# Alignment table in four skewed column segments, coded run ends, an unrolled walk, and the weights' low halves by TensorE

**Trace summary.** One profiled execution on the slowest core, in us unless ns is written; L12 is line 12 of the kernel. 1 busy time (PEld: TensorE's weight loads), 2 busy tenths in 40 slices (PEclk: granted clock), 3 DMA queues, 4 the chain that ended last, 5 costly groups with the idle time before them and its releaser, 6 DMA issues.

```text
span 975.5 us, 18738 instructions
## 1 busy us (share of the span) xinstructions
PE 607.9 (62%) x4878; PEld 535.9 (55%) x4879; DVE 742.2 (76%) x1929; ACT 440.5 (45%) x980; POOL 328.8 (34%) x292
## 2 busy tenths in 40 slices
PE   3777730000000000679921999999999999999994
PEld 3666630000000000568821889988888899889983
DVE  5999979997799779789971667776777667766762
ACT  3988853501502344765420544444444444444440
POOL 2466640000338904377773011221112111221122
PEclk9999975555555555555555999999999999999997
DMA  4654515333551810415666011111111111111100
GB/s 140 198 188 155 195 45 186 85 85 80 149 150 43 241 58 0 143 34 185 203 212 205 12 31 54 45 49 49 54 43 35 49 54 43 44 57 48 42 12 1
DMA packets 70688, 90.28 MB, mean 93 GB/s; under 512 B 6658, under 2 KB 63303, under 8 KB 70504
## 3 DMA queue, kind: packets, MB, share of 16 engines
q1 hardware_dynamic: 58520, 61.14, 22.0%
q0 software_dynamic: 6816, 16.92, 5.0%
q10 hardware_dynamic: 5296, 11.54, 3.5%
HBM read 61.43 MB, written 29.97 MB: 94 GB/s over the span
## 4 chain that ended last, share of the span: by engine, by line
PE 45%; DVE 8%; POOL 7%; issue 4%; ACT 1%; DMA 1%; DVEq 0%; POOLq 0%; SPq 0%; ACTq 0%
PE bank L1254 7%; PE bank L1256 7%; PE bank L1255 7%; PE bank L1273 7%; PE bank L1271 7%; PE bank L1272 7%; POOL sorted_rows L509 7%; DVE work L914 5%; PE bank L1238 2%; PE bank L1202 1%; DVE work L933 1%; DVE w_mem L893 0%; ACT w_mem L613 0%; DVEq L914 0%; POOL w_mem L498 0%
## 5 line engine op out<-in xcount | busy, mean ns | idle before, releaser
L694 ACT ACTIVATE work<-bank,b_s,relu_scale 128x256 f32<-128x256 f32 x312 | 159.1, 560 | 203.3 <-PE bank L1256 201.7
L518 POOL DMA_INDIRECT out<-work x78 | 86.8, 1113 | 355.5 <-DVE work L1117 343.4
L1254 PE MATMUL bank<-work,w_mem 128*128 128x256 f16 x624 | 171.3, 275 | 1.1 <-DVE work L1090 1.1
L1255 PE MATMUL bank<-work,w_mem 128*128 128x256 f16 x624 | 171.3, 275 | 0.0
L1256 PE MATMUL bank<-work,w_mem 128*128 128x256 f16 x624 | 171.3, 274 | 0.0
L1271 PE MATMUL bank<-w_mem 128*128 x624 | 170.1, 273 | 0.0
L1272 PE MATMUL bank<-w_mem 128*128 x624 | 170.1, 273 | 0.0
L1273 PE MATMUL bank<-w_mem 128*128 x624 | 170.1, 273 | 0.0
L1100 DVE CAST w_mem<-work 128x512 f16<-128x512 f32 x156 | 66.4, 425 | 117.2 <-ACT work L694 115.7
L1185 PE MATMUL bank<-ssq,ones_f 128*128 128x8 f32 x4 | 1.2, 372 | 218.5 <-ACT w_mem L598 175.3
L1185 PEld LDWEIGHTS bank<-ssq,ones_f 128*128 128x128 f32 x4 | 1.0, 310 | 218.8 <-ACT w_mem L598 175.4
(11 more groups left out here) (196 smaller groups left out, 1396.9 us busy)
## 6 DMA issues: line engine op xcount, KB each, us to landing
w_mem<-in_L_ffn_W ACTq DMA_DIRECT2D x11, 1024.0 KB, 6.4
work<-sorted_rows SPq DMA_DIRECT2D x39, 260.0 KB, 2.8
w_mem<-in_x SPq DMA_DIRECT2D x32, 256.0 KB, 3.0
work<-in_x SPq DMA_DIRECT2D x6, 1024.0 KB, 6.6
w_mem<-in_L_ffn_W SPq DMA_DIRECT2D x5, 1024.0 KB, 10.9
w_mem<-in_ctx SPq DMA_DIRECT2D x32, 77.0 KB
dist_rows<-w_mem SPq DMA_DIRECT2D x32, 77.0 KB
w_mem<-dist_rows SPq DMA_DIRECT2D x11, 224.0 KB, 3.7
```

Source lines behind the costliest of these rows:

```text
L518: gp.indirect_dma_start(out_rows, bass.IndirectOffsetOnAxis(ap=tile_in[:, q, t, C_ID:C_ID + 1].bitcast(I32), axis=0), y_o[:, q % OUTS, t, ...
L694: last = sc.activation(h_f[:, j, (c % 2) * TR:(c % 2 + 1) * TR], bank[1 + j][:, (c % 2) * TR:(c % 2 + 1) * TR], ACT.Relu, bias=b1_s[:, bas ...
L1254: te.matmul(to, hi, x_hi[:, u, d, :], start=(d == 0), stop=False)
L1255: te.matmul(to, hi, x_lo[:, u, d, :], start=False, stop=False)
```

**Timings so far.**

| what | us |
|---|---|
| time, median of three runs (lowest, highest) | 977.0 (975.55, 977.24) |
| profiled execution, span | 975.5 |
| distances, TensorE's last work of the stage | before 150 |
| last scan that codes the cells (chain of waits) | ends at 319.2 |
| walk (chain of waits) | 323.8 to 395 |
| TensorE's transposition of the path, start | 395.15 |
| first scatter of the move stage, start | 437.0 |
| last scatter landed, its DMA | 523.6 to 526.0 |
| first matmul of the first expert tile | 534.0 |
| TensorE busy over the span | 607.9 (62%) |
| VectorE busy over the span | 742.2 (76%) |
| GpSimd busy over the span | 328.8 (34%) |

**Computes.**

```python
# x: 32 x 256 x 256, ctx: 32 x 77 x 256; for each of the 32:
D = sqrt(max(aa + bb - 2.0 * small @ large.T, 0))     # 77 x 256, large = layernorm(x)
R[i, j] = D[i, j] + min(R[i-1, j], R[i, j-1], R[i-1, j-1])
# backtrack from (76, 255): argmin of (diagonal, up, left), the first one in a tie
expanded = zeros(256, 256).at[j_idx].add(small[i_idx])   # every j gets the rows of its cells
x = x + expanded
# then a top-1 mixture of 8 experts over the 8192 tokens, 256 -> 1024 -> 256
xn = layernorm(layernorm(x)) * ln_g + ln_b
h = relu(xn @ W1[e] + b1[e]); y = (h @ W2[e] + b2[e]) * gate
x = x + y
```

**Change tried.** The cost table is computed in SBUF: 256 columns in four segments of 64, each on its own 32 partitions, segment k running 2k rows late. The distance stores write into it directly, and ScalarE copies the edge column from one segment to the next. The DRAM round trips are gone. Each cell's move is coded as one number; SBUF-to-SBUF DMAs bring the codes into four blocks of rows, and a running maximum fills the runs. The walk is unrolled; ScalarE copies its results block by block. The path's cells come from a distance to the middle of each run in place of a scan. GpSimd's subtractions are gone: TensorE computes scale times w minus the high half in PSUM with a diagonal matrix (f32) and minus the identity (f16), in chunks of 512 columns, and ScalarE casts the result; three weights' chunks come ahead of the path, then two weights' per step of the move stage. The loops of stage one are unrolled as well.

```diff
 SETS = 4
-ROWS = 7
-NCH = T // ROWS
+SEG = 4
+SW = S // SEG
+QUAD = (0, 2, 1, 3)
+LAG = 2
+STEPS = T + LAG * (SEG - 1)
+ROWS = 5
+OFF = 3
+NCH = 4
+PIECES = ((1, 24), (24, 44), (44, 64), (64, 74), (74, 84))
...
+                for k in range(SEG):
+                    sp.dma_start(cost[32 * QUAD[k] + b:32 * QUAD[k] + b + 1, 1 + LAG * k:1 + LAG * k + T, 1:SW + 1],
+                                 dist[:, q, k * SW:(k + 1) * SW]).then_inc(sig[f"dist_stored{q}"], 16)
...
+            def move_column(c, g):
+                i = c * SEG * ROWS + g * ROWS - OFF
+                skip = max(1 - i, 0)
+                for k in range(SEG):
+                    at = i + skip + 1 + LAG * k
+                    sp.dma_start(entry[32 * g:32 * g + 32, c, :].rearrange("p (r j) -> p r j", j=S)[:, skip:ROWS, k * SW:(k + 1) * SW],
+                                 column[32 * QUAD[k]:32 * QUAD[k] + 32, at:at + ROWS - skip, :]).then_inc(sig[f"moved{c}"], 16)
...
-            def low(e, mem_f, mem_h, name):
-                pool.wait_ge(sig[f"{name}_hi"], e + 1)
-                after(pool, sig[f"{name}_lo"], 2 * e)
-                for half in range(2):
-                    src = mem_f[:, (e + 1) * WSLOT + half * WSLOT // 2:(e + 1) * WSLOT + (half + 1) * WSLOT // 2]
-                    hi, lo = (mem_h[:, at:at + WSLOT // 2] for at in (2 * e * WSLOT + half * WSLOT // 2, (2 * e + 1) * WSLOT + half * WSLOT // 2))
-                    gp.tensor_tensor(lo, src, hi, ALU.subtract).then_inc(sig[f"{name}_lo"], 1)
...
+            for s in range(LAG, STEPS):
+                act.wait_ge(sig["scan_done"], s - 1)
+                sc.activation(cost[64:128, s + 1, 0:1], cost[0:64, s - 1, SW:SW + 1], ACT.Copy)
+                sc.activation(cost[32:64, s + 1, 0:1], cost[64:96, s - 1, SW:SW + 1], ACT.Copy).then_inc(sig["edge_ready"], 1)
+                if s < LAG + E - EARLY:
+                    load_w2(act, EARLY + s - LAG)
...
+            def high(n):
+
+                name, e = ORDER[n]
+                mem_f, mem_h, at = (w1_mem, w1_h, e) if name == "w1" else (w2_mem, w2_h, E + e)
+                after(act, sig["lo_made"], CHUNKS * (n - 1) + (CHUNKS // 2 if e else 0))
+                sc.activation(diag[:, n % 2, :], ident[:, :], ACT.Copy, scale=w_scale[:, at:at + 1]).then_inc(sig["diag_ready"], 1)
+                sc.activation(mem_h[:, 2 * e * WSLOT:2 * e * WSLOT + WSLOT], mem_f[:, (e + 1) * WSLOT:(e + 2) * WSLOT], ACT.Copy,
+                              scale=w_scale[:, at:at + 1]).then_inc(sig["hi_made"], 1)
+
...
+            def low(n):
+
+                name, e = ORDER[n]
+                mem_h = w1_h if name == "w1" else w2_h
+                for j in range(CHUNKS):
+                    m = CHUNKS * n + j
+                    act.wait_ge(sig["lo_made"], m + 1)
+                    sc.activation(mem_h[:, (2 * e + 1) * WSLOT + j * 512:(2 * e + 1) * WSLOT + (j + 1) * 512], bank[5 + m % 2][:, :], ACT.Copy)\
+                        .then_inc(sig["lo_kept"], 1)
...
+            for n in range(12):
+                keep_block(n)
+            act.wait_ge(sig["scales_ready"], 1)
+            high(0)
+            for n in range(BEFORE):
+                high(n + 1)
+                low(n)
+            for n in range(12, NCH * SEG - 1):
+                keep_block(n)
+            act.wait_ge(sig["path_read"], 1)
...
-                    starts(step + 2)
-                for e in range(BEFORE_E + 3 * step, min(BEFORE_E + 3 * step + 3, E)):
-                    scale(e, w2_mem, "w2", E)
-                    high(e, w2_mem, w2_h, "w2")
+                    distances(step + 2)
+                for n in range(BEFORE + 2 * step, min(BEFORE + 2 * step + 2, 2 * E)):
+                    if n + 1 < 2 * E:
+                        high(n + 1)
...
+            def table_row(s):
+
+                after(dve, sig["scan_done"], s)
+                after(dve, sig["edge_ready"], s - LAG)
+                ve.tensor_tensor(above[:, s, :], cost[:, s, 0:SW], cost[:, s, 1:SW + 1], ALU.min).then_inc(sig["above_ready"], 1)
+                dve.wait_ge(sig["above_ready"], s + 1)
+                after(dve, sig["edge_ready"], s - LAG + 1)
+                ve.tensor_tensor_scan(cost[:, s + 1, 1:SW + 1], above[:, s, :], cost[:, s + 1, 1:SW + 1], cost[:, s + 1, 0:1], ALU.min, ALU.add)\
+                    .then_inc(sig["scan_done"], 1)
+
+            def columns(n):
+
+                a, z = PIECES[n]
+                rows_n = z - a
+                dve.wait_ge(sig["scan_done"], z - 1)
+                link(ve.tensor_tensor(target[:, 0:rows_n, :], cost[:, a - 1:z - 1, 0:SW], cost[:, a - 1:z - 1, 1:SW + 1], ALU.is_le), wait=False)
+                link(ve.tensor_tensor(not_left[:, 0:rows_n, :], cost[:, a:z, 0:SW], above[:, a - 1:z - 1, :], ALU.is_ge))
+                link(ve.scalar_tensor_tensor(out=target[:, 0:rows_n, :], in0=target[:, 0:rows_n, :], scalar=back[:, 0:1],
+                                             in1=phi_seg[:, :].unsqueeze(1).to_broadcast([P, rows_n, SW]), op0=ALU.mult, op1=ALU.add))
+                ve.tensor_tensor(column[:, a:z, :], not_left[:, 0:rows_n, :], target[:, 0:rows_n, :], ALU.mult).then_inc(sig["column_ready"], 1)
+                dve.wait_ge(sig["column_ready"], n + 1)
+
+            def fill_entry(c):
+
+                dve.wait_ge(sig[f"moved{c}"], 16 * SEG * SEG)
+                ve.tensor_tensor_scan(entry[:, c, :], inside, entry[:, c, :], 0.0, ALU.mult, ALU.max).then_inc(sig["entry_ready"], 1)
+
+            done = 0
+            for n, (a, z) in enumerate(PIECES):
...
+            def walk_row(i):
+                block_n, r = divmod(i + OFF, ROWS)
+                c, g = divmod(block_n, SEG)
+                part = slice(32 * g, 32 * g + 32)
+                link(ve.scalar_tensor_tensor(out=picked[part, r % 2, :], in0=phi[part, :], scalar=walk[part, :, :].rearrange("p c r -> p (c r)").bitcast(BF16)[:, 2 * (c * (ROWS + 1) + r + 1) + 1:2 * (c * (ROWS + 1) + r + 1) + 2],
+                                             in1=entry[part, c, r * S:(r + 1) * S], op0=ALU.is_equal, op1=ALU.mult, accum_out=walk[part, c, r:r + 1]))
+                if r == 0:
+                    cn, gn = divmod(block_n - 1, SEG)
+                    ve.nop().then_inc(sig["block_done"], 1)
+                    link(ve.tensor_copy(walk[32 * gn:32 * gn + 32, cn, ROWS:ROWS + 1], walk[part, c, 0:1]))
+
+            for i in reversed(range(1, T)):
+                walk_row(i)
+                if i == 18:
+                    scales()
+            dve.wait_ge(sig["block_kept"], NCH * SEG - 1)
...
+            def low(n, j):
+
+                name, e = ORDER[n]
+                mem_f, mem_h = (w1_mem, w1_h) if name == "w1" else (w2_mem, w2_h)
+                m = CHUNKS * n + j
+                if j == 0:
+                    pe.wait_ge(sig["diag_ready"], n + 1)
+                    pe.wait_ge(sig["hi_made"], n + 1)
+                after(pe, sig["lo_kept"], m - 1)
+                te.matmul(bank[5 + m % 2][:, :], diag[:, n % 2, :], mem_f[:, (e + 1) * WSLOT + j * 512:(e + 1) * WSLOT + (j + 1) * 512], start=True, stop=False)
+                te.matmul(bank[5 + m % 2][:, :], minus_h[:, :], mem_h[:, 2 * e * WSLOT + j * 512:2 * e * WSLOT + (j + 1) * 512], start=False, stop=True)\
+                    .then_inc(sig["lo_made"], 1)
+
+            for n in range(BEFORE):
+                for j in range(CHUNKS):
+                    low(n, j)
+
             pe.wait_ge(sig["path_done"], 1)
...
                     if step < NG:
                         move(step, q)
+                    m = CHUNKS * BEFORE + 2 * CHUNKS * step + 2 * q
+                    for m in range(m, min(m + 2, 2 * E * CHUNKS)):
+                        low(m // CHUNKS, m % CHUNKS)
```

More of the change, by code:

```diff
@@ L151, in build @@
         w_scale = sb("w_scale", [P, 2 * E])
-        bits_e = sb("bits_e", [P, 2, 1 + E], I32)
+        bits_e = sb("bits_e", [P, 2 * E], I32)
         relu_scale = sb("relu_scale", [P, E])
         y_scale = sb("y_scale", [P, E])
-        path_in = sb("path_in", [B, T + 1])
-        walk = sb("walk", [B, 2, ROWS])
-        path_t = sb("path_t", [T, B])
+        path_in = sb("path_in", [B, NCH * SEG * ROWS + 1])
+        walk = sb("walk", [P, NCH, ROWS + 1])
+        bounds_t = sb("bounds_t", [T, 2, B])
+        middle = sb("middle", [T, B])
+        half = sb("half", [T, B])
         x_logits = sb("x_logits", [P, NTOK // P, E])
@@ L212, in build @@
         area = Area(w2_mem)
[L213 to L224, removed]
+        above = area(STEPS, SW)
+        column = area(STEPS + 1, SW, dt=F16)
         EARLY = area.at // WSLOT
         area = Area(work)
[L228 to L232, removed]
+        cost = area(STEPS + 1, SW + 1)
+        entry = area(NCH, ROWS * S, dt=F16)
+        inside = area(ROWS * S, dt=F16)
+        picked = area(2, S, dt=F16)
+        area = Area(b2_all)
+        not_left = area(24, SW, dt=F16)
+        target = area(24, SW, dt=F16)
+        ec = Area(b2_all)(2, GB, D, parts=T)
```

(174 more changed lines are left out.)

174 lines of the change are left out of this document (62 added, 112 removed).

**Effect.** The edit cost 0.84% of the run time.

| | us |
|---|---|
| time before, median of four runs | 976.56 (975.55 to 977.24) |
| time after, median of four runs | 985.84 (982.92 to 987.32) |
| ratio after to before, 95% interval | 1.0084 (1.0061 to 1.0107) |
| profiled execution after, span | 981.2 |

What follows compares the result with a forecast made beforehand. Serial stages up to the first expert tile were taken to bound the kernel. A walk 83 us earlier, less a longer path to last scatter, gave 33 us faster at full clock, 15 us slower at half; forecast 962 us, range 915 to 1005.

Steps and rivals of the forecast that it cites:

- the start of the table: Distance stage ahead of the cost table: distances end near 155 us; the walk then starts near 241 us, 83 us earlier.
- the bad case: Whole kernel: clock at half throughout and finer distance stores hold the table up by 5 us; then 997 us.
- Table and coding: Between distances and walk: 83 skewed steps take 46 us, coding the columns 25 us, four fills with their transfer 15 us.
- No gain from the start of the walk to the path: Walk to path: three weights' low halves in serial rounds make it 62 to 76 us, against 71 us before.
- A step of the move stage: Move stage: 22 us at full clock, 27 us at half, against about 11; path to last scatter 190 or 224 us.
- The clock reaches full only in part: TensorE's clock: bursts reach full clock only in part, so the time falls between 33 us faster and 15 us slower.
- the two cases: Whole kernel: 33 us faster with TensorE at full clock, 15 us slower at half clock.

**Why the prediction was wrong.**

The main cause of the outcome, 976.6 to 985.8 us: the way from the table's first scan to the walk became 73.5 us shorter, but 29.3 us were given back ahead of it, where SyncE issues four distance stores a batch element in place of one, and 51.7 us behind it, where the weights' low halves on TensorE stand in line with the rank and with ScalarE. With TensorE's low halves left out the kernel took 914.7 us (one run); with GpSimd making them again it took 952.3 us; with two of the four stores left out and all else kept, 966.8 us (one run).

The forecast was 962 us, from a walk that starts at 241 us in place of 324 us and a way from path to last scatter that grows by 61 to 95 us. The walk started at 279.6 us. That is 38.6 us late, in two terms, 21 us in the start of the table and 17.6 us in the table itself. By these sums either of the two alone would have left the kernel faster than before (about 968 and 965 us); together they turned the sign.

- **The start of the table was mis-sized, by 21 us: the failed step.** The prediction took the distances to end near 155 us with the change as without it. The table started at 146.7 us before and at 176.0 us after. The new stores were put at nothing in the sum and at 5 us in the bad case; the table started 29.3 us later than before, of which the 155 us had allowed for 8, and leaving out two of the four stores gave 22.9 us back. In the kernel before VectorE was the busiest engine of the stage (95.4 of 110 us); after, it was busy 79.9 us, and SyncE's queue had no gap. On SyncE's queue a store from 77 partitions into one takes 0.775 us to issue, against 0.33 us for the old one to DRAM; four of them and two loads fill the 4.4 us that a batch element then takes. With stores of 20 rows the issue still took 0.719 us and the first scan came at 167.7 us; with two stores of full size it came at 153.1 us; with the stage's loops rolled up again it stayed at 177.2 us, so it wasn't the unrolled code.
- **Table and coding were mis-sized by 17.6 us.** Forecast 86 us (46 for the steps, 25 for coding, 15 for the fills), measured 103.6 us. The steps took 58.6 us: 0.351 us a scan and 0.225 us a minimum in place of 0.29 and 0.20, and 10.7 us of gaps, 5.0 of them while ScalarE, which carries the edge column, was issuing weight loads. The fills took 11.2 us and waited 11.1 us more for their SBUF-to-SBUF transfers, which SyncE issues at 0.60 us each, 16 a fill: the same price again. Coding took 22.7 us.
- **No gain from the start of the walk to the path, as ScalarE keeps the last blocks only after three weights' low halves: right.** The walk's 76 steps are free of GpSimd now and end 47 us after their start, but the path came 69.3 us after it (71.4 us before), inside the forecast 62 to 76 us. VectorE waited 21.8 us for ScalarE to get through three weights' low halves. With the halves made by GpSimd after the path, the path came 47.5 us after the walk's start.
- **A step of the move stage takes 22 us at full clock and 27 us at half, in place of 11: right in mechanism, the stage a little too long.** Measured 22.0 us, at a granted clock of 0.81 to 0.84. From path to last scatter 190 us were forecast at full clock and 224 us at half; it was 180.1 us to the last scatter's start. Without TensorE's low halves the same stretch took 125.8 us, with the path's cells by distance and the later loads kept, so these didn't make it long.
- **The clock reaches full only in part: right.** It was 0.81 to 0.86 in the move stage while low halves were made, between the two cases of 33 us faster (full) and 15 us slower (half).

The two halves of the sum missed in opposite ways. The walk started 38.6 us later than forecast; from there to the first tile the way grew by 49.7 us (51.7 + 0.1 - 2.1), where the forecast of 962 us implies 68 us. So the 24 us by which the time missed are less than what the failed step and the table cost: had the walk started at 241 us, these sums give 947 us, and the forecast would have been too slow.

What stays open: with one of the four stores of each batch element issued by ScalarE the kernel took 973.9 us and the table began at 164.6 us, not near 150 us. SyncE's queue had gaps again, but loads of x landed later (3.6 us against 2.9 us in the median), and no run separates that from ScalarE's own 0.8 us an issue. Nor is it shown what holds the last 6.4 us with two stores; a gap of 8.3 us in GpSimd's first tables, which the kernel before lacks, may be part of it.

**What to carry to other kernels.**

A DMA's issue is work of the queue that issues it: before one transfer becomes four, price the issues from the trace and add up the queue's time in a round beside the engines' times; here a queue that had been idle two thirds of the round became the slowest part. Work that moves to an idle engine isn't free when the result must go back through a third one in program order: count the hand-overs in a step, and put what others wait for (here the rank and the blocks of the path) ahead of what can wait (here the low halves). A saving of 73.5 us in one stage says nothing until the stages on both sides of it are summed with the same care.

**What the runs showed of the hardware.**

A DMA from 77 partitions into one SBUF partition, 256 bytes a piece, takes 0.775 us to issue, 0.719 us with 20 pieces; the store of the same 77 rows to DRAM, 1 KB each, took 0.33 us to issue. An SBUF-to-SBUF DMA that brings codes from 32 partitions to 32 others took 0.60 us to issue.

The f32 moves with 77 rows left TensorE's clock at 0.50 (1.2 GHz) while it was 94% busy before the change, and at 0.50 in the run without low halves (88.3 of 133 us busy). With the low halves' 128-row products among them the granted clock was 0.81 to 0.86, and a move's matmul took 0.38 us in place of 0.63 us. So the moves themselves became shorter beside the low halves; what that was worth to the stage no run separates. The Trainium skill, TensorE: Matmul & The Clock Gate, section "What's actually happening", has it that the throttled state is the default and that activity releases it; the trace agrees for the low halves and the expert products (0.99), and not for the 77-row moves, so here the measurement decides.

A step of the walk took 2.24 us while GpSimd subtracted halves and 0.49 us otherwise; with GpSimd idle in the kernel after, none of the 76 steps' instructions took over 0.485 us, where the longest before took 2.33 us. The Trainium skill, GPSIMD Engine Reference, section "Key points", says that GpSimd shares its SBUF interfaces with VectorE and contends with VectorE's instructions that have two SBUF inputs; the trace agrees.
